# Single projections of q and k, with shuffle, multiply and add, in an attention and expert kernel on one core

## The chip, the cores and the metric

One core of one Trainium2 chip runs the whole program. The metric is the time of one execution on the device in microseconds (us), lower is better.

## What is computed

The reference is one transformer layer on `x` (32 batches of 128 tokens, 128 features): cross attention with 16 heads of 8, then a feed-forward layer in which every token goes through two of 8 experts. Cut to what matters here:

```python
q = rotary(layernorm(x) @ Wq.T + bq); k = rotary(ctx @ Wk.T + bk); v = ctx @ Wv.T + bv
# rotary on pairs: ra = a*cos - b*sin, rb = b*cos + a*sin
scores = einsum(qh, kh) * 8 ** -0.5 - causal * 1e7
x = x + (softmax(scores) @ vh) @ Wo.T + bo
h = mod(int(layernorm(x)[:, :2].sum(1)), 8)          # experts h and h + 1
x = x + 0.5 * (expert_h(layernorm(x)) + expert_h1(layernorm(x)))   # relu MLP, 128 -> 512 -> 128
```

## The kernel before

The program is written engine by engine: one Python function each for SyncE (loads), GpSimd (POOL), ScalarE (ACT), TensorE (PE) and VectorE (DVE), each of which lists its own instructions in order and waits on semaphores. An engine never passes an instruction of its own that waits.

**Rounds and groups.** Attention goes in 64 numbered rounds, two per batch (half of the heads each); 8 rounds are a group of 4 batches, and there are 8 groups. `of_round` (L254) gives round r its batch n, its half t, its group g and its place h (0 to 7) in the group. Eight lead-in rounds and some rounds behind the last one run the head and the tail of the pipeline. In each round every engine calls its own `round_of`:

- PE (L812): scores of round r + 5 with its mask (`scores` L691, `scores_mask` L697, into `ps_s`), transposed scores of round r (L710, L719, L722, into `ps_t`), the weighting of v (L739), small transposes and the output projection (L750 to L772), then work for group g + 2: the projections (`project` L660, `project_v` L667) and the transposes of the normalised x (L643), and `ranks` (L786 to L790), which counts the tokens per expert.
- DVE (L1063): `maxima` (L1011), a reduction over the scores of a round, must end before PE may write the next scores into the one pair of banks `ps_s` (the wait on `max_done` in `scores`). Around it stand the rotations (`rotate` L988), the evacuation of v (`keep_v` L1000), the residual (L1040), softmax division (L1026, L1028), row statistics (L914, L926, L905) and the routing of finished groups (`route_class` L949 to L954, `route_onehot` L960 and L966, `route_place` L973 to L978).
- ACT (L584): the exponential (L557), evacuations, and the normalisations (`norm_x` L542, `norm_route` L549).
- POOL (L471): sums of the rotation's halves (`add_halves` L455), reciprocal spreads (`rstd` and `rstd2`, L413 to L418), the bias of the output (L441), and the scatter of finished rows by expert into a table in device memory (L464).

**The rotation.** For k and for q PE multiplies twice, by the weights and by the weights with each pair of columns exchanged ("k swapped"). From group 1 on all these results, v and the transposed x pass one after the other through a single PSUM bank, `ps_a`. DVE reads each projection from it, adds its bias and multiplies by the cosine (`half` 0) or the sine table (`half` 1); POOL adds both into `natk` or `natq`, from which SyncE copies blocks.

**The experts.** Once six groups are routed, 17 tiles of 128 rows with known experts can start. From round 64 on tiles are woven with the tail of attention: tile j stands beside round 64 + j, and in the final loop of each engine the round stands ahead of the tile. A tile is `tile_transpose` (L851), `up` (L861, 32 matmul rows' worth of weights staged by DVE in `stage_w1` L1199 and L1201), two halves of relu (ACT L615, DVE L1210), `down` (L874), `finish` (DVE L1217) and the store (POOL L496, L504). The table of the remaining 22 tiles needs the counts of the last group (7): `rest_blocks`, `rest_classes` and `rest_rows` (L1164 to L1190), placed at tiles 9, 10 and 11.

**The start.** SyncE loads x, ctx, `w_rest` and more in that order; ACT issues the load of `w_first` (identity, k weights, tables, biases), clears three buffers `vaug` (L527), of which two come after the first `xT` evacuation, and DVE sets the ones columns in each (`ones_in` L943) before its first round.

Of the kernel before, what the change touches and what calls it, by code (L numbers as in the profile page):

```python
# [11 lines left out]
ALU = mybir.AluOpType  # L12
# [6 lines left out]
GB = 4  # L19
# [23 lines left out]
AHEAD = 5  # L43
FULL = (NG - 2) * GT // P - (E_N - 1)
# [10 lines left out]
def build(nc, a, out):  # L55
    with ExitStack() as ctx:
# [23 lines left out]
        rot2 = sb("rot2", [P, GB, L])  # L80
        natk = [sb(f"natk{i}", [P, GT]) for i in range(3)]
# [85 lines left out]

        KINDS = ("k", "k swapped", "q", "q swapped")
# [22 lines left out]
        sin_done = sem("sin_done")  # L191
        k_rot = sem("k_rot")
# [87 lines left out]
        def _(sp):  # L280
# [14 lines left out]
            load_ctx(0)  # L295
            sp.dma_start(w_rest[:], a["w_rest"]).then_inc(w_rest_in, 16)
# [64 lines left out]
            for r, n, t, g, h in attention_rounds():  # L361
# [4 lines left out]
                if h == 5 and group(g + 2, 1):  # L366
                    k_blocks(g + 2)
# [38 lines left out]
        def _(pool):  # L406
# [38 lines left out]
            def add_halves(g, i):  # L445

                pool.wait_ge(sin_done, 2 * g + i + 1)
# [3 lines left out]
                if i == 1 and g >= 2:  # L451
# [4 lines left out]
                                        ALU.add).then_inc(done, 1)  # L456

# [10 lines left out]
            rstd(0)  # L468
            add_bo(0)

            def round_of(r, n, t, g, h):  # L471

                if h == 0 and group(g + 1, 1):
                    add_halves(g + 1, 1)
                if h == 4 and group(g + 2, 1):
                    add_halves(g + 2, 0)
                if h == 1 and group(g + 2, 1):
                    rstd(g + 2)
                if h == 2 and group(g + 2, 1):
                    add_bo(g + 2)  # L480
                if g - 2 == NG - 1:
                    if h in (0, 1):
                        scatter(g - 2, 2 * h)
                        scatter(g - 2, 2 * h + 1)
                elif group(g - 2):
# [5 lines left out]
                if h == (7 if g < NG else 6) and group(g - 1):  # L491
                    rstd2(g - 1)
# [28 lines left out]
        def _(act):  # L521
            act.dma_start(w_first[:], a["w_first"]).then_inc(w_in, 16)

# [9 lines left out]
            def evac_xT(g):  # L533

                act.wait_ge(xT_ready, g + 1)
                nc.scalar.activation(xT[:], bank(g, "xT"), ACT.Copy).then_inc(xT_in_sb, 1)

# [42 lines left out]
            evac_xT(0)  # L580
            for i in (1, 2):
                clear(vaug[i][:].rearrange("p b h w -> p (b h w)"))

            def round_of(r, n, t, g, h):  # L584
# [8 lines left out]
                if h == 3 and group(g + 2, 1):  # L593
# [9 lines left out]
                if h == 6 and g == NG:  # L603
                    norm_route(g - 1, range(GB))
# [29 lines left out]
        def _(pe):  # L634
            mm, tr = nc.tensor.matmul, nc.tensor.transpose

            def x_transpose(g):

                pe.wait_ge(xn_ready, GB * (g + 1))
                if g >= 1:  # L640
                    pe.wait_ge(sin_done, 2 * g + 1)
                for t in range(GB):
# [3 lines left out]
            def project(g, i):  # L646

                if i == 0:
                    pe.wait_ge(ctx_in[g % 2], 16 * (g // 2 + 1))
                    if g >= 1:  # L650
                        pe.wait_ge(sin_done, 2 * g)
                if i == 2:
                    pe.wait_ge(xT_in_sb, g + 1)
                if i == 1 and g >= 1:
                    pe.wait_ge(cos_done, 2 * g + 1)
                    if g >= 4:
                        pe.wait_ge(place_read, g - 3)
# [4 lines left out]
            def project_v(g):  # L662

                if g >= 1:
                    pe.wait_ge(cos_done, 2 * g + 2)
                for t in range(GB):
# [107 lines left out]
            def ranks(g):  # L774

                pe.wait_ge(oh_ready, g + 1)
                if g + 4 < NG:
                    pe.wait_ge(cos_done, 2 * (g + 4) + 1)
                elif g + 4 == NG:
                    pe.wait_ge(sin_done, 2 * NG)  # L780
# [31 lines left out]
            def round_of(r, n, t, g, h):  # L812
# [20 lines left out]
                if group(g + 2, 1):  # L833
                    if h in (1, 3):
# [3 lines left out]
                    if h in (5, 7):  # L838
# [43 lines left out]
            pe.wait_ge(sin_done, 2 * NG)  # L882
# [15 lines left out]
        def _(dve):  # L898
# [80 lines left out]

            def rotate(g, i, half):  # L980

                dve.wait_ge(proj_ready, 4 * g + 2 * i + half + 1)
# [68 lines left out]
            stats_x(1, range(GB))  # L1051
            ones_in(0)
# [10 lines left out]
            def round_of(r, n, t, g, h):  # L1063
# [4 lines left out]
                if h == 0 and group(g + 1, 1):  # L1068
                    rotate(g + 1, 1, 1)
                if h == 2 and group(g + 2, 1):  # L1070
# [242 lines left out]
```

## Time and profile before

| What | Value |
|---|---|
| Runs | 390.38, 387.95, 387.71 us; median 387.95 us |
| Profiled execution, own time | 388.05 us |
| Its span, first to last instruction | 386.2 us |
| Mean granted TensorE clock | 0.987 |
| Busy share of the span | PE 92%, DVE 70%, ACT 46%, POOL 38% |

The span has three parts: the start and the lead-in up to about 28.6 us, the attention rounds up to about 220 us with the woven tiles behind them up to about 283 us, and a steady run of the remaining tiles. A timeline row gives start, duration, engine, line, operation, output and inputs, how many, and in brackets how long the engine was idle ahead of it and which instruction ended that.

### The profile page before, as it was taken

The numbers are of one execution on the slowest core, as the hardware profiler recorded it, in microseconds if no ns is written. First come the engines' busy times: TensorE is split into PE (matmuls) and PEld (weight loads), VectorE is DVE, ScalarE is ACT, GpSimd is POOL, SyncE is SP. The second block draws the span as 40 slices with busy tenths as digits, with TensorE's granted clock in tenths as the row PEclk, the third lists the DMA queues.
The fourth block names the chain that finished last, engine by engine and source line by source line (L and its number), as shares of the span: only waits on it lengthen the run. The fifth ranks groups of instructions, "written<-read, shape, count | busy, mean of one in ns | idle before, by whom it ended". The sixth has DMA issues, their size and how long they took to land.

```text
span 386.2 us, 10564 instructions
## 1 busy us (share of the span) xinstructions
PE 356.7 (92%) x3621; PEld 250.5 (65%) x3621; DVE 269.6 (70%) x746; ACT 177.2 (46%) x432; POOL 147.2 (38%) x211
## 2 busy tenths in 40 slices
PE   6797999999999999999999899968999999999991
PEld 2333445544545455454445489958899999999990
DVE  5775777887888878877768776656765656656650
ACT  6525545565554655545455553242243433433420
POOL 5324131145435453442413314646243433434432
PEclk9999999999999999999999999989999999999996
DMA  7353330424214221120101211213332111111100
GB/s 240 120 147 106 100 96 29 130 85 146 91 57 150 87 76 67 44 71 30 59 5 42 71 36 57 82 40 95 99 102 64 56 49 57 48 42 60 44 12 1
DMA packets 27860, 28.91 MB, mean 75 GB/s; under 512 B 6033, under 2 KB 21654, under 8 KB 27808
## 3 DMA queue, kind: packets, MB, share of 16 engines
q1 hardware_dynamic: 24880, 21.58, 18.4%
q0 software_dynamic: 2784, 6.32, 4.7%
q8 instruction: 31, 0.51, 0.6%
q10 hardware_dynamic: 144, 0.33, 0.4%
q14 instruction: 21, 0.17, 0.2%
HBM read 16.26 MB, written 7.95 MB: 63 GB/s over the span
## 4 chain that ended last, share of the span: by engine, by line
PE 72%; DVE 15%; issue 3%; ACT 3%; POOL 2%; DMA 1%; DVEq 1%; POOLq 0%
PE ps_s L691 16%; PE ps_s L861 16%; PE ps_t L874 15%; DVE nmax L1011 8%; PE ps_o L739 6%; PE ps_a L660 4%; PE ps_s L697 3%; PE ps_t L710 2%; PE ps_tt L758 2%; PE ps_a L667 2%; DMA xin<-in_x 1%; PE ps_m L750 1%; PE ps_m L772 1%; DVE rt L951 1%; DVE kbuf L1210 1%
## 5 line engine op out<-in xcount | busy, mean ns | idle before, releaser
L557 ACT ACTIVATE ex<-ps_t 128x1024 f32<-128x1024 f32 x64 | 65.5, 1024 | 84.4 <-PE ps_t L722 84.4
L1011 DVE TENSOR_REDUCE nmax<-ps_s 128x8 f32<-128x1024 f32 x62 | 75.8, 1222 | 27.6 <-PE ps_s L697 26.9
L861 PE MATMUL ps_s<-xn,kbuf 128*128 128x128 f32 x624 | 78.9, 280 | 2.0 <-DVE kbuf L1199 1.7
L861 PEld LDWEIGHTS ps_s<-xn,kbuf 128*128 128x128 f32 x624 | 74.4, 195 | 3.5 <-DVE kbuf L1199 2.7
L691 PE MATMUL ps_s<-kbuf,natq 32*128 32x512 f32 x248 | 69.9, 639 | 6.7 <-DVE nmax L1011 5.9
L874 PE MATMUL ps_t<-w,kbuf 128*128 x624 | 76.0, 275 | 0.0
L874 PEld LDWEIGHTS ps_t<-w,kbuf 128*128 128x128 f32 x624 | 73.0, 192 | 0.0
L710 PE MATMUL ps_t<-qblk,natk 32*128 32x512 f32 x256 | 72.1, 639 | 0.6 <-ACT ex L557 0.6
L615 ACT ACTIVATE kbuf<-ps_s,kbuf 128x128 f32<-128x128 f32 x156 | 44.6, 368 | 28.9 <-PE ps_s L861 28.9
L504 POOL DMA_INDIRECT out<-qblk x39 | 45.9, 1177 | 20.6 <-issue 20.6
L1210 DVE TENSOR_SCALAR kbuf<-ps_s,kbuf 128x128 f32<-128x128 f32 x156 | 43.8, 343 | 5.8 <-PE ps_s L861 4.2
L1199 DVE COPY kbuf<-w 128x1032 f32 x39 | 27.4, 704 | 22.7 <-issue 20.7
L739 PE MATMUL ps_o<-ex,vaug 128*32 128x128 f32 x1024 | 41.2, 279 | 0.6 <-ACT oT L565 0.6
L691 PEld LDWEIGHTS ps_s<-kbuf,natq 32*128 32x128 f32 x248 | 18.7, 183 | 32.5 <-DVE nmax L1011 25.0
L608 ACT ACTIVATE xn<-ps_a 128x128 f32<-128x128 f32 x39 | 10.8, 277 | 61.4 <-PE ps_a L851 61.4
L496 POOL TENSOR_TENSOR gate<-half 128x1 f32<-128x1 f32 x39 | 7.7, 197 | 74.6 <-DVE qblk L1217 74.2
L739 PEld LDWEIGHTS ps_o<-ex,vaug 128*32 128x32 f32 x1024 | 24.0, 109 | 18.0 <-issue 17.1
L464 POOL DMA_INDIRECT rows<-xr,rowi x32 | 31.9, 998 | 9.0 <-issue 6.7
L1217 DVE SCALAR_TENSOR_TENSOR qblk<-ps_t,qblk 128x128 f32<-128x128 f32 x39 | 11.3, 290 | 24.8 <-PE ps_t L874 24.8
L988 DVE SCALAR_TENSOR_TENSOR rot<-ps_a,w_first 128x512 f32<-128x512 f32 x28 | 20.9, 745 | 8.3 <-PE ps_a L660 8.2
L719 PE MATMUL ps_t<-nmr,masks 32*128 32x512 bf16 x128 | 24.4, 374 | 0.0
L697 PE MATMUL ps_s<-masks 32*128 32x512 bf16 x124 | 23.8, 374 | 0.0
(143 smaller groups left out, 466.9 us busy)
## 6 DMA issues: line engine op xcount, KB each, us to landing
qblk<-rows SPq DMA_DIRECT2D x39, 128.5 KB, 2.1
w<-in_L_ffn_W SPq DMA_DIRECT2D x8, 512.0 KB
xin<-in_x SPq DMA_DIRECT2D x8, 256.0 KB, 4.1
cT<-in_ctxT SPq DMA_DIRECT2D x8, 256.0 KB, 3.0
kbuf<-natk SPq DMA_DIRECT2D x32, 64.0 KB, 3.2
qblk<-natq SPq DMA_DIRECT2D x32, 64.0 KB, 2.2
rows<-cols SPq DMA_DIRECT2D x9, 128.5 KB, 2.6
nmr<-nmt SPq DMA_DIRECT2D x64, 4.0 KB
```

What stands on the lines that cost most here:

```text
L464: nc.gpsimd.indirect_dma_start(rows, bass.IndirectOffsetOnAxis(ap=rowi[g % 2][:, t:t + 1], axis=0), xr[g % 3][:, t, :], None).then_inc(row ...
L504: nc.gpsimd.indirect_dma_start(out.rearrange("b l d -> (b l) d"), bass.IndirectOffsetOnAxis(ap=xt[r][:, 2 * D:XW].bitcast(U32), axis=0), x ...
L557: nc.scalar.activation(ex[:, r % EXB], ps_t[:].rearrange("p b (h l) -> p (b h) l", h=HQ), ACT.Exp, scale=SCALE).then_inc(exp_done, 1)
L615: i = nc.scalar.activation(hid[j % 2][0][:, c, :], ps_s[:, 0, c * P:(c + 1) * P], ACT.Relu, bias=w1s[j % 2][:, 0, DFF + c:DFF + c + 1])
L691: mm(heads(s_bank(p), j), natq[g % 2][q, tok], kblk[g % 2][q, :, tok], start=True, stop=False, skip_group_check=True)
L697: mm(heads(s_bank(p), j), maskq[q, :], maskk[q, :].rearrange("p (h l) -> p h l", h=1).to_broadcast((RG, HQ, L)), start=False, stop=True, s ...
L710: mm(heads(ps_t, j), natk[g % 3][q, tok], qblk[g % 2][q, :, tok], start=True, stop=False, skip_group_check=True)
L739: x = mm(ps_o[i * RG:(i + 1) * RG, u // SLOTS, :], v[:, at:at + RG], ex[:, r % EXB, j * HQ + i, :], start=(u % SLOTS == 0), stop=(u % SLOT ...
L861: i = mm(ps_s[:, e, c * P:(c + 1) * P], w1s[j % 2][:, e, c * P:(c + 1) * P], xtT[j % 2], start=True, stop=True)
L874: i = mm(ps_y[j % 2], hid[j % 2][e][:, c, :], w2[:, bass.ds(cls + e, 1), c, :].rearrange("p e d -> p (e d)"), start=(e == 0 and c == 0), s ...
L1011: nc.vector.tensor_reduce(nmax[m % 2][:, half * 2 * HQ:(half + 1) * 2 * HQ], bank[:].rearrange("p b (h l) -> p (b h) l", h=HQ), AX.X, ALU. ...
L1210: i = ts(hid[j % 2][1][:, c, :], ps_s[:, 1, c * P:(c + 1) * P], w1s[j % 2][:, 1, DFF + c:DFF + c + 1], 0.0, ALU.add, ALU.max)
```

## The change

From group 2 on (`SOLO`) PE makes only one projection of k and one of q. ACT evacuates it with its bias into `raw`, DVE exchanges the rows of a pair with a shuffle into `swapped`, POOL multiplies `raw` by the cosines and `swapped` by the sines and adds both, as before. With that, `ranks` and `route_place` move by one place (3 and 4 of a group), `route_onehot` and the shuffle stand behind `maxima`, the copies of k blocks are issued one round later, and four scatters move to rounds 5 and 6. In the woven tiles DVE's round is cut in two: what stands behind `maxima` comes after the tile's relu; `ranks` and `route_place` of the last group come one tile later, its spread comes ahead of one scatter, its normalisation is split over two tiles, and the table of the remaining tiles is spread over tiles 9 to 12. At the start `w_first` is loaded by SyncE behind x and ctx, and the statistics and the normalisation of group 1 come earlier.

```diff
+SOLO = 2
...
             load_ctx(0)
+            sp.dma_start(w_first[:], a["w_first"]).then_inc(w_in, 16)
             sp.dma_start(w_rest[:], a["w_rest"]).then_inc(w_rest_in, 16)
...
-                if h == 5 and group(g + 2, 1):
+                if h == (5 if g + 2 < SOLO else 6) and group(g + 2, 1):
                     k_blocks(g + 2)
...
+            def times_cos(g, i):
+
+                pool.wait_ge(raw_in_sb, solo_no(g, i))
+                pool.wait_ge((q_rot, k_rot)[i], g + i)
+                nc.gpsimd.tensor_tensor(rot1[:], raw[:].rearrange("p (b l) -> p b l", b=GB), by_table(cosT),
+                                        ALU.mult).then_inc(cos_done, 1)
...
             rstd(0)
+            rstd(1)
             add_bo(0)
...
+                if h == 0 and group(g + 1, SOLO):
+                    times_sin(g + 1, 1)
                 if h == 0 and group(g + 1, 1):
                     add_halves(g + 1, 1)
+                if h == 3 and group(g + 2, SOLO):
+                    times_cos(g + 2, 0)
+                if h == 4 and group(g + 2, SOLO):
+                    times_sin(g + 2, 0)
...
+                if h == (7 if g < NG else 6) and group(g - 1):
+                    rstd2(g - 1)
...
+                elif g - 2 == NG - 2:
+                    if h in (3, 4, 5, 7):
+                        scatter(g - 2, min(h - 3, 3))
...
+                if h == 7 and group(g + 2, SOLO):
+                    times_cos(g + 2, 1)
...
+                nc.scalar.activation(raw[:], ps_a[:], ACT.Identity, bias=bcol[:, 2 * i:2 * i + 1]).then_inc(raw_in_sb, 1)
...
             evac_xT(0)
+            norm_x(1)
             for i in (1, 2):
                 clear(vaug[i][:].rearrange("p b h w -> p (b h w)"))
...
+                if h in (2, 6) and group(g + 2, SOLO):
+                    evac_raw(g + 2, h // 4)
...
-                if h == 6 and g == NG:
-                    norm_route(g - 1, range(GB))
+                if h in (6, 7) and g == NG:
+                    norm_route(g - 1, (2 * h - 12, 2 * h - 11))
...
-                    if h in (1, 3):
+                    if h == 1 or h == 3 and g + 2 < SOLO:
                         project(g + 2, h // 2)
...
-                    if h in (5, 7):
+                    if h == 5 or h == 7 and g + 2 < SOLO:
                         project(g + 2, h // 2)
...
-                if h == 2 and group(g - 2) and g - 2 < NG - 1:
+                if h == (3 if g + 2 < NG else 2) and group(g - 2) and g - 2 < NG - 1:
                     ranks(g - 2)
-                if h == 7 and g == NG:
-                    ranks(g - 1)
+                if h == 0 and g == NG + 1:
+                    ranks(g - 2)
...
+                nc.vector.stream_shuffle(swapped[:], raw[:], SWAP).then_inc(swap_done, 1)
...
             stats_x(1, range(GB))
+            variance_x(1)
             ones_in(0)
...
+            def rest_of_round(r, n, t, g, h):
+
+                if h == 3 and group(g + 2, SOLO):
+                    swap_pairs(g + 2, 0)
+                if h == 7 and group(g + 2, SOLO):
+                    swap_pairs(g + 2, 1)
+                if h == 2 and group(g - 2) and g + 2 < NG:
+                    route_onehot(g - 2)
...
                 if FIRST_SLOT + j < TO:
                     round_of(*of_round(FIRST_SLOT + j))
                 if j == 9:
-                    rest_blocks()
-                if j == 10:
-                    rest_classes()
-                if j == 11:
-                    rest_rows()
+                    places_known()
                 if j + 1 < NT:
                     stage_w1(j + 1)
                 relu(j)
+                if FIRST_SLOT + j < TO:
+                    rest_of_round(*of_round(FIRST_SLOT + j))
+                if j == 9:
+                    blocks_of(NG - 1, ALU.is_gt)
+                if j == 10:
+                    rest_blocks()
+                if j == 11:
+                    rest_classes()
+                if j == 12:
+                    rest_rows()
                 finish(j - 1)
```

Line numbers below are those of each program; in the new one `maxima` is L1086, the shuffle L1053, the classes L1018 to L1023, the one-hot L1029 and L1035, the place L1042 to L1047.

DVE in a group with routing, from behind the maxima of round 1 to the maxima of round 2, before:

```order
L949 TENSOR_REDUCE rt<-xr0 128x4
L951 TENSOR_TENSOR rt<-rt,row_consts 128x4x34
L954 TENSOR_REDUCE rt<-rt 128x4
L988 SCALAR_TENSOR_TENSOR rot1<-ps_a,w_first 128x512
L960 TENSOR_TENSOR rt<-rt,row_consts 128x4x48
L966 TENSOR_REDUCE oh1<-rt 128x32
L1018 TENSOR_TENSOR nmt0<-ps_m,nmt0 16x128
L1011 TENSOR_REDUCE nmax1<-ps_s 128x8
```

The same place now, up to the place of the routed rows in round 4:

```order
L1018 TENSOR_REDUCE rt<-xr0 128x4
L1020 TENSOR_TENSOR rt<-rt,row_consts 128x4x34
L1023 TENSOR_REDUCE rt<-rt 128x4
L1093 TENSOR_TENSOR nmt0<-ps_m,nmt0 16x128
L1086 TENSOR_REDUCE nmax1<-ps_s 128x8
L1029 TENSOR_TENSOR rt<-rt,row_consts 128x4x48
L1035 TENSOR_REDUCE oh1<-rt 128x32
L1115 TENSOR_TENSOR xr1<-xb0,ps_m 128x128
L1101 RECIPROCAL rden1<-ps_tt 128x16
L1103 TENSOR_TENSOR attn1<-ps_tt,rden1 128x128
L1086 TENSOR_REDUCE nmax0<-ps_s 128x8
L1053 STREAM_SHUFFLE swapped<-raw 128x512
```

The rotation is gone from ahead of the maxima, and the two instructions of the one-hot have moved behind them.

ACT at the start, before (`xn` is the normalised x, `vaug` the cleared buffers):

```order
L542 ACTIVATE xn0<-xin0,lnb 128x128 x4
L536 ACTIVATE xT<-ps_m 128x512
L527 ACTIVATE vaug1<-zero 128x2048
L527 ACTIVATE vaug2<-zero 128x2048
L542 ACTIVATE xn1<-xin1,lnb 128x128 x4
```

ACT at the start, now:

```order
L602 ACTIVATE xn0<-xin0,lnb 128x128 x4
L588 ACTIVATE xT<-ps_m 128x512
L602 ACTIVATE xn1<-xin1,lnb 128x128 x4
L579 ACTIVATE vaug1<-zero 128x2048
L579 ACTIVATE vaug2<-zero 128x2048
```

The normalisation of group 1 has passed the two clears.

DVE in the woven tiles, tile 7, from its staging on (`rt` and `oh1` are the last group's classes), before:

```order
L949 TENSOR_REDUCE rt<-xr1 128x4
L951 TENSOR_TENSOR rt<-rt,row_consts 128x4x34
L954 TENSOR_REDUCE rt<-rt 128x4
L960 TENSOR_TENSOR rt<-rt,row_consts 128x4x48
L966 TENSOR_REDUCE oh1<-rt 128x32
L271 TENSOR_LOAD tcls_i0
L271 ISA x2
L1199 ISA
L1199 COPY kbuf1<-w1 128x1032
```

The same tile now:

```order
L1287 COPY kbuf1<-w1 128x1032
L1289 ISA
L1289 TENSOR_TENSOR qblk0<-qblk0,b2h 128x128
L1298 TENSOR_SCALAR kbuf0<-ps_s,kbuf1 128x128 x4
L1018 TENSOR_REDUCE rt<-xr1 128x4
L1020 TENSOR_TENSOR rt<-rt,row_consts 128x4x34
L1023 TENSOR_REDUCE rt<-rt 128x4
L1029 TENSOR_TENSOR rt<-rt,row_consts 128x4x48
L1035 TENSOR_REDUCE oh1<-rt 128x32
L1305 SCALAR_TENSOR_TENSOR qblk0<-ps_t,qblk0 128x128
```

The classes of the last group, which wait for its normalisation, stand behind the staging of tile 8 and the relu of tile 7, where they stood ahead of both.

## Rows read from the trace of the kernel before

**Rows 1.** Groups 4, 6: us; busy PE, PEld, DVE, ACT, POOL; clock, DMA, GB/s

```profile
126.61:151.73 25.12, 24.47 (x292) 12.49 (x292) 20.83 (x53) 14.12 (x30) 11.37 (x16) 1.00 0.27 88
...
176.84:198.55 21.71, 19.89 (x272) 10.10 (x271) 16.81 (x41) 11.57 (x24) 7.17 (x10) 1.00 0.12 40
```

**Rows 2.** Timeline of PE, group 4, rounds 2 to 4

```profile
132.40 0.70 PE L691 MATMUL ps_s<-kbuf,natq 32*128 32x512 f32 x2
...
135.21 0.31 PE L786 MATMUL ps_a<-place,w_first 128*128 128x40 f32 x2
...
136.04 0.70 PE L691 MATMUL ps_s<-kbuf,natq 32*128 32x512 f32 x2 [0.41 <-DVE nmax L1011]
...
138.19 1.02 PE L660 MATMUL ps_a<-cT,w_first 128*128 128x512 f32 x2
139.15 0.70 PE L691 MATMUL ps_s<-kbuf,natq 32*128 32x512 f32 x2
```

**Rows 3.** Timeline of PE, group 6, two rounds with no projection

```profile
187.80 0.70 PE L691 MATMUL ps_s<-kbuf,natq 32*128 32x512 f32 x2 [0.34 <-DVE nmax L1011]
...
190.49 0.70 PE L691 MATMUL ps_s<-kbuf,natq 32*128 32x512 f32 x2
```

**Rows 4.** Timeline of DVE, group 4 rounds 1 and 2, then groups 6 and 7

```profile
132.03 0.91 DVE L951 TENSOR_TENSOR rt<-rt,row_consts 128x136 f32<-128x136 f32 x1
...
133.19 0.74 DVE L988 SCALAR_TENSOR_TENSOR rot<-ps_a,w_first 128x512 f32<-128x512 f32 x1
...
134.69 1.20 DVE L1011 TENSOR_REDUCE nmax<-ps_s 128x8 f32<-128x1024 f32 x1
...
189.21 1.23 DVE L1011 TENSOR_REDUCE nmax<-ps_s 128x8 f32<-128x1024 f32 x1 [1.10 <-PE ps_s L697]
...
203.99 0.30 DVE L951 TENSOR_TENSOR rt<-rt,row_consts 128x136 f32<-128x136 f32 x1
```

**Rows 5.** Timeline of POOL, group 4 round 1

```profile
131.51 1.27 POOL L441 TENSOR_TENSOR xb<-xin,row_consts 128x512 f32<-128x512 f32 x1
```

**Rows 6.** Groups by line, POOL: busy us, mean ns of one, idle before

```profile
L464 POOL DMA_INDIRECT rows<-xr,rowi x32 | 31.9, 998 | 9.0 <-issue 6.7 <-POOL xr L462 2.3
```

**Rows 7.** Timeline of DVE, the start

```profile
9.95 0.87 DVE L914 BATCH_NORM_STATS2 stats<-xin 128x6 f32<-128x128 f32 x4
...
16.49 0.38 DVE L905 BATCH_NORM_AGGREGATE mv<-stats 128x2 f32<-128x6 f32 x4 [0.23 <-DVE place L1060]
```

**Rows 8.** Timeline of ACT, the start

```profile
11.71 3.70 ACT L527 ACTIVATE vaug<-zero 128x2048 f32<-128x2048 f32 x2
```

**Rows 9.** Timeline of PE, the lead-in

```profile
17.56 1.12 PE L660 MATMUL ps_a<-cT,w_first 128*128 128x512 f32 x2 [0.34 <-DVE rot L988]
...
20.64 0.66 PE L643 MATMUL ps_a<-w_first,xn 128*128 128x128 f32 x4 [0.68 <-ACT xn L542]
```

**Rows 10.** Timeline of PE, tiles 7 and 8, then tiles 14 and 15

```profile
248.51 1.95 PE L861 MATMUL ps_s<-xn,kbuf 128*128 128x128 f32 x16
...
255.55 0.42 PE L786 MATMUL ps_o<-place,w_first 128*128 128x40 f32 x2 [3.31 <-DVE oh L966]
...
256.76 3.60 PE L861 MATMUL ps_s<-xn,kbuf 128*128 128x128 f32 x16 [0.52 <-DVE kbuf L1199]
...
283.70 0.50 PE L861 MATMUL ps_s<-xn,kbuf 128*128 128x128 f32 x3
...
287.38 1.95 PE L861 MATMUL ps_s<-xn,kbuf 128*128 128x128 f32 x16
```

**Rows 11.** Timeline of DVE, the table of the remaining tiles, then a steady tile

```profile
262.61 0.16 DVE L1121 TENSOR_TENSOR cnt<-place,row_consts 128x8 f32<-128x8 f32 x1
...
264.68 0.15 DVE L1172 TENSOR_SCALAR shift<-tiles_of 128x1 f32<-128x1 f32 x1
...
287.54 0.29 DVE L1217 SCALAR_TENSOR_TENSOR qblk<-ps_t,qblk 128x128 f32<-128x128 f32 x1 [0.73 <-PE ps_t L874]
```

**Rows 12.** Stretch behind PE's wait; columns as in Rows 1

```profile
258.00:260.00 2.00, 2.00 (x12) 2.00 (x11) 1.34 (x6) 1.14 (x4) 1.16 (x2) 0.50 0.00 0
```

More of the change, by code:

```diff
@@ L80, in build @@
         rot2 = sb("rot2", [P, GB, L])
+        raw = sb("raw", [P, GT])
+        swapped = sb("swapped", [P, GT])
         natk = [sb(f"natk{i}", [P, GT]) for i in range(3)]
@@ L166, in bank, with solo_no, projections @@
             return ps_a[:]
+        SWAP = [p ^ HQ for p in range(RG)]
+        def solo_no(g, i):
+            return 2 * (g - SOLO) + i + 1
+        def projections(g, i, half):
+            return 4 * g + 2 * i + half + 1 if g < SOLO else 4 * SOLO + solo_no(g, i)
         KINDS = ("k", "k swapped", "q", "q swapped")
@@ L191, in build @@
         sin_done = sem("sin_done")
+        raw_in_sb = sem("raw_in_sb")
+        swap_done = sem("swap_done")
         k_rot = sem("k_rot")
@@ L480, in round_of @@
                     add_bo(g + 2)
+                if h == (7 if g < NG else 6) and group(g - 1):
+                    rstd2(g - 1)
                 if g - 2 == NG - 1:
[L482 to L485, printed above, removed]
+                    if h in (1, 2):
+                        scatter(g - 2, 2 * h - 2)
+                        scatter(g - 2, 2 * h - 1)
+                elif g - 2 == NG - 2:
+                    if h in (3, 4, 5, 7):
+                        scatter(g - 2, min(h - 3, 3))
+                elif g - 2 == NG - 3:
+                    if h in (3, 4):
+                        scatter(g - 2, 2 * h - 6)
+                        scatter(g - 2, 2 * h - 5)
+                elif g - 2 == NG - 4:
                     if h in (3, 5):
@@ L490, in round_of @@
                         scatter(g - 2, 3)
-                if h == (7 if g < NG else 6) and group(g - 1):
-                    rstd2(g - 1)
+                elif group(g - 2):
+                    if h in (5, 6):
+                        scatter(g - 2, 2 * h - 10)
+                        scatter(g - 2, 2 * h - 9)
+                if h == 7 and group(g + 2, SOLO):
+                    times_cos(g + 2, 1)
             def pass_gate(j):
@@ L592, in round_of @@
                         evac_attnT(n - 3)
-                if h == 3 and group(g + 2, 1):
+                if h in (2, 6) and group(g + 2, SOLO):
+                    evac_raw(g + 2, h // 4)
+                if h == 3 and group(g + 2, 2):
                     norm_x(g + 2)
@@ L1087, in round_of @@
                     maxima(p)
-                if h == 0 and group(g + 2, 1):
+            def rest_of_round(r, n, t, g, h):
[5 more added lines that the diff above has]
+                    route_onehot(g - 2)
+                if h == 0 and group(g + 2, 2):
                     variance_x(g + 2)
```

61 lines of the change are left out of this document (42 added, 19 removed).

## The prediction

> **What bounds the kernel now.** I read the busy shares first: PE at 92% looks like the bound of everything. Then the stretches, one per group of eight rounds [rows 1]. A group with projections takes 25.12 us with PE busy for 24.47; a group without them takes 21.71 us with PE busy for only 19.89. So the projections cost 3.41 us of time for 4.58 us of PE work, and in their absence something else holds the rounds. The reader should see here that a removed matmul is not worth its whole length.
>
> What holds them is in the PE timeline [rows 3] and DVE's beside it [rows 4]. Two bare rounds begin 2.69 us apart (190.49 - 187.80), and the first of them begins when PE's wait for `nmax` ends. The maxima start at 189.21, 1.41 us behind the start of the scores, take 1.23, end at 190.44, and the next scores begin 0.05 later: 1.41 + 1.23 + 0.05 = 2.69. This loop of scores, mask, maxima, next scores is the floor of a round; PE's work is the bound only where it is longer.
>
> With that floor the rounds of group 4 can be read [rows 2]. Round 2 lasts 3.64 us (132.40 to 136.04). PE was idle for its last 0.41, so DVE was late: the maxima started at 134.69, that is 2.29 behind the scores instead of 1.41, because a slow L951 (0.91), the rotation (0.74) and the one-hot stand ahead of them [rows 4]. Round 3 lasts 3.11 us. Its other work is through when the projection starts, 2.15 behind the scores (138.19 - 136.04), and the remaining 0.96 is the projection: PE's bound. Round 7 holds the same matmuls as round 3.
>
> In the woven tiles [rows 10] the up-projection of tile 7 starts at 248.51 and that of tile 14 at 283.70, 35.19 us for seven tiles. A steady tile takes 3.68 (287.38 - 283.70), so seven take 25.8, and the ranks 0.42 (from 135.21 to the idle time that begins at 135.63 [rows 2]). Some 9.0 us are lost: 3.31 + 0.52 of waits around the last group's ranks, 1.65 because tile 8 then ran at half the clock (3.60 against 1.95; the granted clock behind the wait is 0.50, the lower of the two levels [rows 12]), and 3.5 in tiles 9 to 13, where DVE works on the table. Everything after tile 14 is steady and untouched.
>
> **The change part by part.**
>
> *Two projections fewer per group.* Round 3 loses its 0.96 of PE work and gets the ranks (0.42): 2.15 + 0.42 = 2.57 is below the floor, so it becomes 2.69, a gain of 0.42. Round 7 becomes 2.69 as well, another 0.42. What is late next is the loop of the maxima, which takes back the rest of each projection.
>
> *Rotation and one-hot gone from ahead of the maxima.* Round 2 falls from 3.64 to 2.69, 0.95, since PE's part without the ranks lies lower still. This needs routing, so it holds for the rounds of groups 2 to 5: 4 x (0.95 + 0.42 + 0.42) = 7.2. The rounds of groups 0 and 1, which project for groups 2 and 3, have no routing; I count rounds 3 and 7 alone, 2 x 0.84 = 1.7. Sum of attention: 8.9 us.
>
> *The shuffle on DVE, two per group.* It is not in the trace. Below it stands half of the reduction over twice the elements, 1.23 / 2 = 0.61; above it the rotation over the same 512 elements, 0.74 [rows 4]. I take 0.61: it too reads one tile once. Between the end of a maxima and the data of the next lie 2.69 - 1.23 = 1.46 us, which the shuffle shares with the small place and split instructions, so both ends are hidden. Without that cover each 0.1 us too much would cost 0.1 twelve times. The Trainium skill ("VectorE: DVE Perf Modes", section "The perf-mode tier table (the rule you actually need)") gives about 2400 ns for a shuffle of 2048 elements; an estimate from it is 0.60 us for 512, with which the sum stays as it is. No run yet shows it.
>
> *Four multiplications on POOL per group.* The row of the same form, a 128x512 tensor with a broadcast one, takes 1.27 [rows 5]. POOL's 11.37 us per group [rows 1] become 11.37 + 5.1 = 16.5 of about 23.3: hidden, and no gain, for POOL is nowhere late before. The tight chain is that of q: shuffle after the maxima of round 7 (0.61), sine product and sum (2 x 1.27), so `natq` is ready some 3.2 us into the next group; the scores that need it come three rounds in (3 x 2.69 = 8.1). Behind that sum wait POOL's reciprocal spreads, and on SyncE the copies of q blocks and then the rows of maxima. The slack of 4.9 us covers them. The product of k has nearly a group.
>
> *Two evacuations on ACT per group.* A clear of 2048 columns takes 3.70 / 2 [rows 8], so 512 columns cost about 0.5. They stand ahead of an exponential that waits for PE anyhow, on an engine busy for 14.12 of 25.12 [rows 1]: nothing. The k blocks issued a round later have a group in hand.
>
> *The start.* Normalisation of group 1 passes the two clears of `vaug`, and DVE's program still waits for both clears before its first round. Before, the variance started at 16.49 [rows 7] and PE could transpose the result at 20.64 [rows 9]: 4.15 us. Now the variance follows the statistics (9.95 + 0.87 = 10.8), the normalisation ends at about 15.0, and the clears (3.70) at 18.7. DVE's first rotation, the one that PE waits for at 17.56, comes about 1.9 us later (18.7 against 16.49, less the variance that no longer stands there). PE's wait of 0.68 for the normalised x goes. Net loss 1.2. PE's idle time of 0.34 there grows past 2 us; in the woven tiles 3.31 of idle time was followed by the lower clock, which cost 1.65. I count a third, 0.6: in all 1.8 us lost. The ends: a gain of 0.7 (only the wait goes, DVE not late) and a loss of 2.9. `w_first` behind x and ctx moves the same bytes; x may land earlier, but that chain ends in the same wait for the clears, so I count nothing.
>
> *The woven tiles.* The last group's ranks come one tile (3.68) later, and its spread stands ahead of one scatter and of the store behind it, about 2 us of POOL time (0.998 for an issue [rows 6]): more than the 3.83 of waits, so those and the half clock go. The table is not smaller: 8 linked DVE instructions took 2.22 us (262.61 to 264.83 [rows 11]), 19 then some 5.3, now spread over four tiles in which DVE idles 0.73 each for PE [rows 11], 2.9 in all. DVE falls 2.4 us behind, and most of that reaches PE: I leave 2.0 of the 9.0 in place and take a gain of 7.0. The ends are 3.8, the waits alone, and 9.0.
>
> *Sum.* 8.9 + 7.0 - 1.8 = 14.1 us, from the profiled execution's own 388.05: 373.95. The median of the runs is 0.1 below that execution, so 373.9.
>
> **The rivals.**
>
> *B. The woven tiles get back the waits alone.* DVE's table, now behind the relu, delays `finish` and the stores, and the next tiles' loads come late. For it: the table keeps its length; against it: it stands behind what PE needs. Gain 3.8 instead of 7.0: 377.1.
>
> *C. DVE does not come down to the floor.* L951 took 0.91 while POOL's bias sum ran (131.51 to 132.78 [rows 5]), and 0.30 later with POOL at rest [rows 4]: 0.61 of blocking. There are four more such POOL instructions per group. If the classes and the one-hot are each held up by 0.61 beyond the slack in the four groups with routing, 4 x 1.22 = 4.9: 378.8. A shuffle over 0.8 would cost about as much. Against it: most products fall in rounds in which DVE has no such instruction. The Trainium skill ("SBUF — State Buffer", section "Who interferes with whom") says that a VectorE instruction with two SBUF inputs and a GpSimd instruction that reads SBUF lock each other out for a whole instruction; the two rows agree.
>
> *D. Slower: POOL sets the group.* A product of m us makes a routed group 11.37 + 4m long. It eats the 5.2 us that tiles and start bring once each of four groups is 1.3 above 25.1, that is from m = 3.76. At 4.2 a group takes 28.2: 4 x 3.1 - 5.2 = 7.2 over, 395.2. For it: products have no row on POOL. Against it: a sum of the same form takes a third of that.
>
> **How the numbers follow.** The forecast has 0.66, B 0.14, C 0.13, D 0.04, and 0.03 is left for losses that add up to within 1%, about what a measurement of this kernel can tell from no change (384 to 392). Forecast, B and C are all faster by more than that: 0.93 faster, 0.03 the same, 0.04 slower. The low end takes 9.0 in the tiles and no loss at the start: 387.95 - 17.9 = 370; the high end takes in C and a little of the start: 379.5.
>
> **What would show it.** Right: rounds 2, 3 and 7 of groups 2 to 5 at 2.69 and a group near 23.3; products of 1.27 and shuffles near 0.6; no PE wait of 3 us at the last group's ranks and no clock of 0.50 near them; the first rotation of group 1 near 18.7, the first full round near 30.4 instead of 28.6. Wrong: rounds 3 and 7 still near 3.1, L1020 or L1029 near 0.9 with maxima late behind them, POOL busy through whole groups, or PE waiting for staged weights in tiles 9 to 14.

## The result, and the profile after

The changed kernel takes 387.67 us (median of 20 executions, 382.13 to 389.20); the kernel before, run beside it, 389.11 (median of 20, 387.71 to 390.89): 1.4 us or 0.4% faster, where 373.9 us had been forecast with a range up to 379.5. The ratio 0.9925, 95% interval 0.9900 to 0.9949, is taken over the fast runs alone, 11 of the changed kernel's 20. The profiled execution of the changed kernel took 387.9 us with a span of 386.0; its mean granted clock is 0.960 against 0.987, and in all 20 executions it lies between 0.953 and 0.977.

The place where the gain went is in the page's 40 slices of the new kernel. In the row of TensorE's clock each digit is the granted share of a slice in tenths:

```profile
## 2 busy tenths in 40 slices
PE   6779889999999999999999989999999999999991
PEclk9955599999999999999999999999999999999998
```

From the third slice to the fifth (19 to 48 us) the clock is at half, while PE is shown busy for seven to nine tenths: a busy share says nothing of how fast the work goes. The same in stretches of the new kernel (length, then busy time and instructions of PE, its weight loads, DVE, ACT, POOL; granted clock, DMA share, GB/s); the first is one period of the routed groups, from round 30 to round 38, to be held against [rows 1]:

```profile
130.21:153.80 23.59, 22.94 (x288) 12.48 (x287) 19.77 (x54) 15.38 (x32) 16.30 (x21) 1.00 0.32 104
...
0.00:20.00 20.00, 14.03 (x34) 5.87 (x34) 10.65 (x28) 12.00 (x14) 10.07 (x17) 1.00 0.55 169
20.00:40.00 20.00, 18.25 (x44) 6.66 (x44) 10.07 (x16) 1.61 (x4) 1.26 (x1) 0.51 0.25 76
40.00:60.00 20.00, 17.56 (x167) 7.30 (x170) 10.78 (x21) 10.30 (x19) 7.98 (x9) 0.81 0.31 86
```

What ends at half clock begins with a wait. PE's timeline of the start (start, duration, engine, line, what, count, idle time ahead and its releaser), one row of the kernel before, then the new one, which answers to [rows 9]:

```profile
18.61 1.13 PE L691 MATMUL ps_t<-kbuf,natq 32*128 32x512 f32 x4
```

```profile
18.05 0.41 PE L766 MATMUL ps_s<-masks 32*128 32x512 bf16 x2
21.75 2.08 PE L727 MATMUL ps_a<-cT,w_first 128*128 128x512 f32 x2 [3.30 <-DVE rot L1063]
23.76 2.08 PE L760 MATMUL ps_t<-kbuf,natq 32*128 32x512 f32 x4
```

Before, the four matmuls of a round's scores (L691 there, L760 here) took 1.13 us in the lead-in; here 2.08. PE waits 3.30 us for DVE's first rotation of group 1, and the work behind it takes nearly twice as long. DVE's timeline says what the rotation waited for, and ACT's why that was late ([rows 7, 8] before):

```profile
8.92 0.75 DVE L1063 SCALAR_TENSOR_TENSOR rot<-ps_s,w_first 128x512 f32<-128x512 f32 x1 [3.96 <-PE ps_s L727]
...
11.82 0.87 DVE L983 BATCH_NORM_STATS2 stats<-xin 128x6 f32<-128x128 f32 x4
12.79 0.38 DVE L974 BATCH_NORM_AGGREGATE mv<-stats 128x2 f32<-128x6 f32 x4
...
20.60 0.11 DVE L1012 MEMSET vaug<- 128x64 f32 x1
20.95 0.75 DVE L1063 SCALAR_TENSOR_TENSOR rot<-ps_a,w_first 128x512 f32<-128x512 f32 x1 [0.23 <-DVE place L1136]
```

```profile
15.23 1.65 ACT L602 ACTIVATE xn<-xin,lnb 128x128 f32<-128x128 f32 x4 [2.92 <-POOL lnb L434]
16.79 3.69 ACT L579 ACTIVATE vaug<-zero 128x2048 f32<-128x2048 f32 x2
```

The clears end at 20.48, the ones columns are set at 20.60, the rotation follows. Round 0 begins at 40.59 instead of 28.73, and group 0 takes 25.19 us although it holds less work than before, when it took 23.51.

Everything else came near the forecast. The groups of instructions that are new (busy time and mean of one in ns, then idle time ahead):

```profile
L482 POOL TENSOR_TENSOR rot<-raw,w_first 128x512 f32<-128x512 f32 x12 | 15.3, 1275 | 6.1 <-ACT raw L596 5.8 <-issue 0.2
L1053 DVE STREAM_SHUFFLE swapped<-raw 128x512 f32<-128x512 f32 x12 | 8.7, 725 | 0.0
L596 ACT ACTIVATE raw<-ps_a,w_first 128x512 f32<-128x512 f32 x12 | 8.2, 687 | 1.7 <-PE ps_a L727 0.2
```

A product on POOL takes 1.27 us, a shuffle 0.73, an evacuation 0.69. And PE in the woven tiles, where [rows 10] had waits of 3.31 and 0.52 and a tile at half clock:

```profile
255.18 1.95 PE L930 MATMUL ps_s<-xn,kbuf 128*128 128x128 f32 x16
...
259.47 2.02 PE L930 MATMUL ps_s<-xn,kbuf 128*128 128x128 f32 x16 [0.44 <-ACT kbuf L678]
...
263.12 0.31 PE L855 MATMUL ps_o<-place,w_first 128*128 128x40 f32 x2
```

The last group's ranks (L855) start with no wait and tile 8 runs at full clock. The remaining table tiles are steady, 3.68 us each. Against the kernel before, the first round comes 11.9 us later, the way from there to tile 7 is 5.2 shorter (although group 0 is 1.7 longer), and the tiles behind it are 6.5 shorter: together +0.2, what the two spans show within 0.4.

### The profile page after: what moved, and what is told of

Read it like the earlier page. It is cut to its first block, busy times and chain, and to the rows that moved or that the text cites. A ratio compares the mean times of both kernels' runs of the same rounds, so it can differ in the third digit from the quotient of the medians.

```text
span 386.0 us, 10597 instructions
## 1 busy us (share of the span) xinstructions
PE 358.2 (93%) x3597; PEld 252.6 (65%) x3597; DVE 263.5 (68%) x746; ACT 184.5 (48%) x444; POOL 179.3 (46%) x235
## 4 chain that ended last, share of the span: by engine, by line
PE 73%; DVE 11%; issue 4%; POOL 3%; DMA 3%; ACT 3%; SPq 2%; POOLq 0%; DVEq 0%
PE ps_s L760 18%; PE ps_s L930 14%; PE ps_t L943 13%; DVE nmax L1086 8%; PE ps_o L808 5%; PE ps_a L727 4%; PE ps_s L766 3%; PE ps_t L779 3%; PE ps_tt L827 2%; PE ps_a L736 2%; PE ps_m L841 1%; DMA w_first<-in_w_first 1%; POOL out L558 1%; DMA out<-qblk 1%; PE ps_t L760 1%
## 5 line engine op out<-in xcount | busy, mean ns | idle before, releaser
L1086 DVE TENSOR_REDUCE nmax<-ps_s 128x8 f32<-128x1024 f32 x62 | 75.9, 1224 | 39.6 <-PE ps_s L766 38.4
L760 PE MATMUL ps_s<-kbuf,natq 32*128 32x512 f32 x248 | 73.7, 671 | 8.7 <-DVE nmax L1086 7.4
L930 PE MATMUL ps_s<-xn,kbuf 128*128 128x128 f32 x624 | 76.8, 276 | 0.5 <-ACT kbuf L678 0.4
L779 PE MATMUL ps_t<-qblk,natk 32*128 32x512 f32 x256 | 74.1, 654 | 0.6 <-ACT ex L617 0.6
L930 PEld LDWEIGHTS ps_s<-xn,kbuf 128*128 128x128 f32 x624 | 73.0, 192 | 1.1 <-issue 0.6
L558 POOL DMA_INDIRECT out<-qblk x39 | 46.7, 1197 | 20.3 <-issue 20.3
L760 PEld LDWEIGHTS ps_s<-kbuf,natq 32*128 32x128 f32 x248 | 19.6, 191 | 29.3 <-DVE nmax L1086 22.9
L489 POOL TENSOR_TENSOR rot<-swapped,w_first 128x512 f32<-128x512 f32 x12 | 15.3, 1274 | 29.6 <-DVE swapped L1053 29.6
L766 PE MATMUL ps_s<-masks 32*128 32x512 bf16 x124 | 24.9, 391 | 0.0
```

The source lines that it names most:

```text
L558: nc.gpsimd.indirect_dma_start(out.rearrange("b l d -> (b l) d"), bass.IndirectOffsetOnAxis(ap=xt[r][:, 2 * D:XW].bitcast(U32), axis=0), x ...
L760: mm(heads(s_bank(p), j), natq[g % 2][q, tok], kblk[g % 2][q, :, tok], start=True, stop=False, skip_group_check=True)
L766: mm(heads(s_bank(p), j), maskq[q, :], maskk[q, :].rearrange("p (h l) -> p h l", h=1).to_broadcast((RG, HQ, L)), start=False, stop=True, s ...
L779: mm(heads(ps_t, j), natk[g % 3][q, tok], qblk[g % 2][q, :, tok], start=True, stop=False, skip_group_check=True)
L930: i = mm(ps_s[:, e, c * P:(c + 1) * P], w1s[j % 2][:, e, c * P:(c + 1) * P], xtT[j % 2], start=True, stop=True)
L1086: nc.vector.tensor_reduce(nmax[m % 2][:, half * 2 * HQ:(half + 1) * 2 * HQ], bank[:].rearrange("p b (h l) -> p (b h) l", h=HQ), AX.X, ALU. ...
```

## The experiments

The theory after the result: the normalisation of group 1, placed ahead of ACT's two clears, makes DVE's first rotation late; PE runs dry; the clock falls, and stays low through the lead-in. The gain of the rest is real but is paid out again there.

**The clears put back ahead of the normalisation** (the rest of the changed start stays):

```diff
             evac_xT(0)
-            norm_x(1)
             for i in (1, 2):
                 clear(vaug[i][:].rearrange("p b h w -> p (b h w)"))
+            norm_x(1)
```

> The changed kernel with one ACT line moved: the normalisation of group 1 goes back behind the two clears of vaug. Theory (the late clears let PE idle for 3.3 us, after which the clock stayed at half until about 46 us): the first rotation of group 1 is back near 16 to 17 us, PE's gap ahead of the second k projection is under 1.5 us, the clock is full from about 10 us on, round 0 starts near 28 to 29 us instead of 40.6, and the time falls by 12 to 14 us, to 373 to 376. Rival 1 (the order of the first loads is at fault: the first k projection came late and slow): round 0 stays past 35 us and the time past 382. Rival 2 (the slow clock is brought on by the lighter load of PE in the groups): the clock stays low for some 20 us all the same.

Measured: 375.49 us (median of 5, 372.64 to 381.72; before 389.33), ratio 0.9645 (0.9595 to 0.9696). One line moved back gives 12 us. From 8 us on PE's timeline has no wait over 0.8 us in the lead-in, and its lines have their old lengths:

```profile
16.71 1.13 PE L727 MATMUL ps_a<-cT,w_first 128*128 128x512 f32 x2
17.77 1.13 PE L760 MATMUL ps_t<-kbuf,natq 32*128 32x512 f32 x4
```

Round 0 begins at 27.13. In one of the five executions (381.72 us) the mean granted clock was 0.968 all the same. The order of two instructions on an engine that is idle half of the time had decided.

**The wait filled with matmuls** (eight of 128x512 into an unused bank ahead of the late wait, as the kernel's own warm-up does):

```diff
                 if i == 1 and g >= 1:
+                    if g == 1:
+                        warm(4)
                     pe.wait_ge(cos_done, 2 * g + 1)
```

> The changed kernel with the late clears left as they are, and four rows of warm matmuls of zeros (results never read) on PE right ahead of the wait for the first rotation of group 1. Theory (not the wait itself but the clock that falls in it costs the time): round 0 is late by the wait alone, 31 to 33 us instead of 40.6 (28.6 before), the clock is full throughout the lead-in, the time 376 to 379. Rival (the clears hold up DVE and everything behind it, whatever the clock): round 0 stays near 38 to 41 us, the time near 386.

Measured: 377.53 us (377.26 to 378.79), ratio 0.9684 (0.9645 to 0.9722). The rotation is nearly as late as in the changed kernel (20.07 us against 20.95), and yet the granted clock is 1.00 from 20 us to behind the start of round 0 (length, then busy time and instructions as above; granted clock, DMA share, GB/s):

```profile
20.00:33.00 13.00, 12.75 (x54) 5.19 (x56) 10.32 (x15) 1.13 (x3) 1.27 (x1) 1.00 0.40 117
```

From the projection behind the filled wait (22.27) to round 0 (32.59) it is 10.3 us, in the changed kernel 18.8. So of the loss the lateness is the small part; the clock is the large one.

**The same eight behind the wait:**

```diff
                     pe.wait_ge(cos_done, 2 * g + 1)
+                    if g == 1:
+                        warm(4)
```

> The changed kernel, with eight extra matmuls of 128x512 (the same as the warm-up ones, into a bank not yet in use) on PE directly behind the late wait at the start, so the wait of 3.3 us stays and the eight follow it; their result is used nowhere. Theory: the long half-clock stretch belongs to what PE did behind the wait and not to the wait alone; behind the full-size matmuls the granted clock is back at 1.00 before the 20 us that it took in the changed kernel are over, the eight cost 5 to 7.4 us, the lead-in behind them about 10 us instead of 18.6, and the time is 380 to 386. Rival: once lowered the clock stays down for as long as before whatever PE does; then the eight cost 7.4 us on top, and the time is about 395.

Measured: 383.35 us (382.30 to 384.45; before 389.5), ratio 0.9831 (0.9791 to 0.9871). The wait of 3.29 us is there and the eight start at half clock; the next projection is at full:

```profile
21.53 6.78 PE L868 MATMUL ps_o<-attnT 128*128 128x512 f32 x8 [3.29 <-DVE rot L1065]
28.14 1.02 PE L729 MATMUL ps_a<-cT,w_first 128*128 128x512 f32 x2
29.09 1.13 PE L762 MATMUL ps_t<-kbuf,natq 32*128 32x512 f32 x4
```

6.8 us of work whose result nobody uses made the kernel 4.3 us faster by the medians. By stretches of 1 and 2 us the clock was low from 20.9 to 27.8 us here, and in the changed kernel, where PE did the lead-in's own work behind the wait, from 20.4 to 47.7: 27 us. What PE does behind such a wait is part of its price.

**The load of `w_first` issued by ACT again:**

```diff
-            sp.dma_start(w_first[:], a["w_first"]).then_inc(w_in, 16)
...
         def _(act):
+            act.dma_start(w_first[:], a["w_first"]).then_inc(w_in, 16)
```

> The changed kernel with the load of w_first issued by ACT again, as before the change; the rest of the start as changed. Theory (the clears are at fault): the first k projection may come at full clock again, but PE still idles 2 to 3.5 us ahead of the second one, the clock still falls for 10 us or more, and the time stays within 3 us of the changed kernel, 384 to 388. Rival (order of loads): 373 to 377.

Measured: 385.42 us, median of 10 that spread from 375.66 to 391.30. Three of them took up to 378.91 us with mean granted clocks of 0.985 to 0.994, seven took 383.33 and more with 0.955 to 0.971. The wait of 2 to 3.5 us that was expected is not there in the profiled one (375.66): PE waits 0.79 us for the rotation, which begins at 18.60, and the clock holds. PE is late there itself, for its projection of q took 3.41 us instead of 1.96, at a granted clock of 0.50. So with the load on ACT the clock falls in some executions and not in others. The load by itself does not bring the loss, for with the clears first it stands where the change put it and the 12 us are gone; how much it adds to the late clears is not separated by this run.

**The start alone, the woven tiles alone, the single projections alone**, each on the kernel before, with the lines of the shown diff that belong to it. Of the start: the load, `rstd(1)`, `norm_x(1)`, `variance_x(1)`. Of the tiles: the cut of DVE's round, the spread table, the last group's ranks, place, spread, normalisation and scatters. Of the projections: the rest, but with two scatters of group 6 in a place of their own, as told below.

> The kernel before with the changed start alone: w_first loaded by SyncE behind x and ctx, statistics, spread and normalisation of group 1 early, that normalisation ahead of the two clears. Double projections and woven tiles as before. Theory: the same 3.3 us gap and half clock as in the changed kernel, round 0 near 40 us, the time 398 to 403, 10 to 14 above before. Rival (the slow lead-in needs the new group work, or the loss is no part of the start): 386 to 391.

Measured: 400.23 us (398.84 to 402.06), ratio 1.0256 (1.0205 to 1.0307): 10.9 us lost, with a wait of 3.18 and a first round at 40.87.

> The kernel before with the changes to the woven tiles and the last group alone; the start and the double projections stay as before. Theory (the term of the forecast): the waits around the last group's ranks, the half clock behind them and most of what the table held up go, 7.0 us: about 382.3 against 389.3 before, and tile 14's up-projection 28 us behind that of tile 7 instead of 35.2. Rival B of the forecast: the waits alone, 3.8 us: 385.5.

Measured: 383.0 us (381.93 to 384.53), ratio 0.9822 (0.9780 to 0.9864). The profiled one (384.53) is the slowest of the four. In it tile 14's up-projection comes 27.8 us behind tile 7's, near the 28 of the theory (35.2 before), but the steps to tiles 15 and 16 then take 5.8 and 5.3 us instead of 3.68: PE waits 1.88 us for the rows of tile 15, and the granted clock behind that is 0.50 (283 to 286 us). Up to tile 16 only 3.65 us are left of the gain, the size of rival B; what holds up the rows of tile 15 is taken up with the last run.

> The kernel before with the single projections alone (shuffle, products on POOL, ranks and place one place later); start and woven tiles as before. The forecast's term was 8.9 us: 380.4 against 389.3. Theory now, from the groups of the changed kernel (four of 23.6 us instead of 25.1, two 0.86 shorter): 6.1 + 1.7 = 7.8 us: 381.5, with round 1 of a routed group at 3.30 us and round 2 at 2.78. Rival: POOL's products are in the way somewhere that the groups do not show (the tail, the scatters), and the gain is under 6 us: over 383.3.

Measured: 377.82 us (376.88 to 378.60), ratio 0.9705 (0.9666 to 0.9743): 11.7 us, more than either theory. In the profiled execution the attention rounds gave 7.7, as now expected; another 3.5 came from the woven tiles. These were not left quite as they had been: in the kernel before two scatters of group 6 stand ahead of the last group's spread on POOL, and in this run they stand behind it. POOL's timeline before and here (L413 and L428 begin the spread):

```profile
247.91 0.97 POOL L464 DMA_INDIRECT rows<-xr,rowi  x1 [0.30 <-issue]
249.18 0.96 POOL L464 DMA_INDIRECT rows<-xr,rowi  x1 [0.30 <-issue]
250.22 0.24 POOL L413 TENSOR_SCALAR ln2b<-mv 128x4 f32<-128x4 f32 x1
```

```profile
240.26 0.24 POOL L428 TENSOR_SCALAR ln2b<-mv 128x4 f32<-128x4 f32 x1
...
244.22 1.04 POOL L497 DMA_INDIRECT rows<-xr,rowi  x1 [0.31 <-issue]
```

Counted from the up-projection of tile 7 (248.51 and 241.08) the spread begins 2.53 us earlier, and by as much PE's wait ahead of the last group's ranks is shorter, 0.78 us instead of 3.31. The clock is 1.00 behind it:

```profile
245.59 0.41 PE L859 MATMUL ps_o<-place,w_first 128*128 128x40 f32 x2 [0.78 <-DVE oh L1039]
...
246.79 2.39 PE L934 MATMUL ps_s<-xn,kbuf 128*128 128x128 f32 x16 [0.51 <-DVE kbuf L1288]
```

So the single projections by themselves are worth the 7.7 us of the rounds. Of the 3.5, 2.5 are the shorter wait, which goes with the moved scatters, and the rest is not separated. This run and the one before it shorten the same wait, so their gains do not add: 11.7 + 6.5 - 10.9 = 7.3 us against the 1.4 of the whole change.

**The two small losses in a routed group.** Round 1 had gone from 3.10 to 3.30 us and round 2 to 2.78 instead of 2.69. In the changed kernel ACT's timeline shows what stands ahead of the exponential that round 1's transposed scores wait for:

```profile
137.00 0.36 ACT L625 ACTIVATE oT<-ps_o 128x256 f32<-128x256 f32 x1
137.26 0.25 ACT L637 ACTIVATE attnT<-ps_tt 128x128 f32<-128x128 f32 x1
137.42 0.87 ACT L609 ACTIVATE xr<-xr,ln2b 128x128 f32<-128x128 f32 x2
138.19 1.00 ACT L617 ACTIVATE ex<-ps_t 128x1024 f32<-128x1024 f32 x1
```

It ends at 139.19; PE began round 1's scores at 139.03, and the transposed ones, which run beside them in other rounds, at 139.24. And DVE's class comparison with POOL's rows of the same time:

```profile
141.79 1.31 DVE L1020 TENSOR_TENSOR rt<-rt,row_consts 128x136 f32<-128x136 f32 x1
```

```profile
141.67 1.27 POOL L457 TENSOR_TENSOR xb<-xin,row_consts 128x512 f32<-128x512 f32 x1
```

Two edits on the kernel with the clears first, one each:

```diff
-                if h == 0 and group(g - 2) and g - 2 < NG - 1:
-                    norm_route(g - 2, (2, 3))
                 if 0 <= r < PAIRS:
                     exp(r)
+                if h == 0 and group(g - 2) and g - 2 < NG - 1:
+                    norm_route(g - 2, (2, 3))
```

> The kernel with the clears first, and on ACT the second half of the normalisation of a routed group moved behind the exponential of the same round. Theory: now that round 7 is short, the exponential of round 0 ends 2.8 us behind that round's scores because two normalisations and three evacuations stand ahead of it, so the transposed scores of round 1 start 0.20 late and PE works through its projection 0.20 later; with the normalisation behind, round 1 falls from 3.30 to 3.10 and a routed group from 23.59 to 23.39. Rival: the exponential is late for its own input, or the maxima take the 0.20 back in round 2 (its classes already end late): the group stays at 23.5 to 23.6.

```diff
                 if h == 4 and group(g + 2, 1):
                     add_halves(g + 2, 0)
+                    add_bo(g + 2)
...
-                if h == 2 and group(g + 2, 1):
-                    add_bo(g + 2)
```

> The kernel with the clears first, and POOL's bias sum of a group moved from round 2 of the preceding pair of groups to behind the sum of the halves of k in round 4, so that it no longer runs beside DVE's classes. Theory: DVE's L1020 took 1.31 us because it stood beside that sum until it ended; it comes down to 0.30, round 2 of a routed group from 2.78 to 2.69, so a routed group from 23.59 to 23.50. Rival: it is the product with the cosines behind it, or the block only moves to another DVE instruction; then the group stays at 23.59 or grows.

With the normalisation behind, round 1 takes 3.10 and a routed group 23.40: the 0.20 was ACT's. The one execution took 384.99 us all the same: its clock fell at the start, behind waits of 0.65 and 0.69 us, and stayed at half to about 45 us with PE at work for most of it (length, PE busy, granted clock, DMA share, GB/s):

```profile
14.00:18.00 4.00, 2.66 (x10) 1.00 0.13 49
18.00:34.00 16.00, 16.00 (x42) 0.50 0.31 95
...
42.00:46.00 4.00, 4.00 (x21) 0.59 0.07 25
46.00:50.00 4.00, 2.75 (x51) 1.00 0.60 207
```

With the bias sum later the comparison takes 0.302 us (eight times, 0.301 to 0.335), where in the changed kernel those of groups 2 to 5 took 1.31 to 1.34, and a routed group 23.59 as before (374.23 us, one execution). So the sum did hold DVE up for a whole microsecond, and that cost nothing: DVE now idles 1.14 us there until the next scores are ready. Where the 0.09 us of round 2 come from stays open.

**All of it**, with the padding rows' eight loads spread over four tiles:

```diff
-                if j == FULL - 2:
+                if j == FULL - 4:
                     sp.wait_ge(pad_ready, 1)
-                    write_pads(sp, range(E_N // 2))
-                if j == FULL - 1:
-                    write_pads(sp, range(E_N // 2, E_N))
+                if j >= FULL - 4:
+                    write_pads(sp, range(2 * (j - FULL + 4), 2 * (j - FULL + 5)))
```

> Clears first, bias sum later, normalisation behind the exponential, and the eight loads of padding rows spread two by two ahead of the loads of tiles 13 to 16, where four stood ahead of tile 15 and four ahead of tile 16. Theory: 4 x (0.20 + 0.09) = 1.2 us from the groups, and the step from tile 14's up-projection to tile 15's falls from 5.8 to about 3.7 us: 2 us; together 3.2 below the kernel with the clears first, 375.5 - 3.2 = 372.3, 17 us below the kernel before. Rival: tile 15 waits for its buffer's store and not for the loads of padding; the step stays at 5 us and the time near 374.5.

Measured: 371.58 us (median of 6, 370.30 to 372.65; before 389.11), ratio 0.9531 (0.9493 to 0.9570), faster than both kernels. Tile 14 to tile 15 is 4.21 us instead of 5.76, and in PE's timeline the wait for the loaded rows is gone (1.63 us ahead of tile 15 in the kernel with the clears first):

```profile
267.83 2.39 PE L928 MATMUL ps_s<-xn,kbuf 128*128 128x128 f32 x16
...
271.93 0.27 PE L918 MATMUL ps_a<-w_first,qblk 128*128 128x128 f32 x1
272.04 1.95 PE L928 MATMUL ps_s<-xn,kbuf 128*128 128x128 f32 x16
```

Round 0 came at 29.05 in this execution and at 27.13 in that of the clears alone, so the two spans differ by only 0.4 us; from round 0 to the end of PE's last instruction it is 333.1 us against 335.3, a gain of 2.2 where 3.2 had been expected.

## Why the prediction was wrong

The direction was right, the size was wrong by 13.8 us, and nearly all of it is one term. In the profiled execution the start cost 11.9 us up to round 0 and 2.4 in group 0 (25.19 against 22.76 with the clears first), 14.3 where 1.8 had been forecast; by itself, on the kernel before, it lost 10.9.

**The start, the step that failed.** The prediction had the chain (normalisation, clears, ones columns, rotation) and the risk to the clock, and then put a size to it: "I count a third, 0.6: in all 1.8 us lost". Two parts of that were off.
- The lateness: the rotation was put at 18.7 and came at 20.95. The chain was started from the statistics at 9.95 [rows 7], but these stand behind DVE's first rotations, and they began at 11.82: 1.9 of the 2.25 us. The load of `w_first`, for which the prediction counted "nothing", has little part in that. PE's wait for it ended at 6.72, where before its wait for ctx ended at 6.56. What grew is the first projection, and it did so with the load as it had been, too (before, changed, woven tiles alone):

```profile
6.56 1.95 PE L660 MATMUL ps_s<-cT,w_first 128*128 128x512 f32 x4 [1.86 <-DMA cT<-in_ctxT]
```

```profile
6.72 3.67 PE L727 MATMUL ps_s<-cT,w_first 128*128 128x512 f32 x4 [1.84 <-DMA w_first<-in_w_first]
```

```profile
6.42 3.66 PE L665 MATMUL ps_s<-cT,w_first 128*128 128x512 f32 x4 [1.55 <-DMA cT<-in_ctxT]
```

In the twelve profiled executions of this case it took from 1.95 to 3.78 us, with either order of loads; in that of the single projections alone, 2.84 at a granted clock of 0.50 (7.6 to 10.4 us). The profile of the changed kernel shows no lower clock there (1.00 in 0 to 10 us), so why it was slow in that execution stays open. It is not what loses the time: with the clears first it took 3.71 us in the profiled execution of the last run ("All of it"), and the wait for the rotation was 0.38 us.
- The clock: its price was taken from the one row at hand, the tile at half clock (1.65 us [rows 10]), and a third of that. In the changed kernel it cost 18.8 - 10.3 = 8.5 us in the lead-in and 25.19 - 22.76 = 2.4 in group 0: 10.9 us, eighteen times the 0.6. The row showed a tile of full 128x128 matmuls, with which the clock was back at 1.00 within some 4 us (0.50 from 257 to 260 us, 1.00 from 261 to 263); the lead-in has other matmuls behind its wait. The row's size was carried to a place to which it did not belong, and the bound ("a loss of 2.9") was built on it too.

No rival held this case: B, C and D looked for the loss in the tiles, on DVE and on POOL, and a time within 1% had been left 0.03.

**Attention, 8.9 forecast, 7.7 measured** (by the run with the single projections alone; a routed group 25.12 to 23.59, 1.53 instead of 1.79). Rounds 3 and 7 fell as forecast, to 2.66 and 2.69. Round 2 fell by 0.85 instead of 0.95. Round 1, of which nothing was said, grew by 0.20: the shorter round 7 lets PE catch up with ACT's exponential, which the prediction had put down as waiting "for PE anyhow". Group 0 gave 0.75 instead of 0.84, group 1 0.86.

**The new operations.** Products 1.27 us as forecast; POOL is busy for 16.30 us of a routed group (16.5 forecast), so rival D was never near. Shuffle 0.725 instead of 0.61, near the upper bound of 0.74, and hidden. The Trainium skill's figure ("VectorE: DVE Perf Modes", section "The perf-mode tier table (the rule you actually need)") had given an estimate of 0.60; the measured 0.725 is 0.12 above it, and the measurement decides. Evacuation 0.69 instead of 0.5, hidden.

**Rival C.** Its mechanism is there and its price is not: L1020 was held for 1.0 us in each of groups 2 to 5, as the bias edit shows (1.31 to 0.30). The Trainium skill ("SBUF — State Buffer", section "Who interferes with whom") states that rule, and the trace agrees with it; but the comparison has that much room before the next maxima, and the time did not move.

**The woven tiles, 7.0 forecast, 6.5 measured** in the changed kernel, from tile 7 to tile 16 (36.03 us against 42.55), and 5.7 with the clears first. The waits and the half clock went as forecast. Tiles 9 to 12, beside which DVE works on the table, are steady at 3.68 to 3.70 us; the largest part of what stayed is the step to tile 15 (4.98 us), where PE waits 0.83 us for the tile's rows, and this the prediction did not see.

## What to carry to other kernels

Before an instruction is moved, follow what stands behind it on its own engine to the first wait of the bound engine, and start that chain from the rows as they will be, not as they were. Price a gap on TensorE by what runs after it at half clock, over the whole stretch until the clock returns, and not by the gap; a run of warm-up matmuls in the gap is a cheap way to test it. And where one edit has shortened a loop, look at the engine that was a little earlier than the bound one: it is the next to be late.

## What was not expected of the hardware

- The granted clock stayed at its lower level for 27 us in the changed kernel, and for as long in the run with the normalisation behind, with PE at work; with eight 128x512 matmuls of 128 rows behind the same wait it was back in 6.9 us, with the 128x128 ones of a tile, in the kernel before, within 4. What in the lead-in's matmuls keeps it low is not shown.
- A start with waits of 0.65 and 0.69 us lost the clock in one execution, one with waits of 0.66 and 0.38 kept it; of the 13 executions with the clears first two lost it (mean clocks of 0.956 and 0.968). One kernel, its load issued by ACT, took between 375.7 and 391.3 us from execution to execution.
- An instruction of DVE that takes 0.30 us took 1.31 beside one on POOL, and no time was lost by it.
